# Attention and feed-forward block on eight cores: 21 query projections moved from the first stage into the score stream of head 0

## The diff under test

Blocks 1 to 3 of the query projections keep only pair 0 (heads 0 and 1) in stage 1; the other 3 x 7 = 21 become items of the score stream. The first nine stand at its head, the other twelve before every third score unit of head 0 (which has 68 units), from unit 2 to unit 35. Each is the same eight matmuls into a stream bank, evicted by ScalarE. The query weights stay in memory behind buffers that are written later, and loads that read the moved queries wait for them.

```diff
+LATE = (1, 2, 3)
...
     def block(b):
-        return [("q", b, oc) for oc in range(8)] + [(k, b, g) for g in range(2) for k in ("qa", "qb")]
+        return [("q", b, oc) for oc in range(1 if b in LATE else 8)] + [(k, b, g) for g in range(2) for k in ("qa", "qb")]
...
-    out = [("value", 0, i) for i in range(8)]
+
+    late = [("query", pair, b) for pair in range(1, 8) for b in LATE]
+    out = late[:9] + [("value", 0, i) for i in range(8)]
+    late = late[9:]
...
+        if late and U % 3 == 2:
+            out.append(late.pop(0))
         out.append(("st", U))
...
-            t_pe += 0.48
+            t_pe += 1.8 if stream[i][0] == "query" else 0.48
...
         def load_q(h):
+            if h >= 2:
+                e.wait_ge(s_kev, copied("query", h // 2, LATE[-1]))
...
+            elif STREAM[n][0] == "query":
+                _, pair, b = STREAM[n]
+                for dc in range(8):
+                    ins = e.matmul(bank, WQ[:, dc, pair * 128:(pair + 1) * 128],
+                                   XNQ[:, dc, b * 512:(b + 1) * 512],
+                                   start=(dc == 0), stop=(dc == 7))
+                ins.then_inc(s_kv, 1)
...
+            elif kind == "query":
+                into = QC[:, pair, part * 512:(part + 1) * 512]
...
+            if h == 2 and qb == 0:
+                e.wait_ge(s_kv, PASSED.index(("query", 7, LATE[-1])) + 1)
```

More of the change, by code:

```diff
@@ L74, in place @@
         return at.get(step)
-    while len(pe) < 104 or len(read) < len(pe):
+    while len(pe) < 56 + len(blocks) or len(read) < len(pe):
         options = []
@@ L112, in projection_orders @@
                                                       range(4 * q[1], 4 * q[1] + 4))), 1, "step", q)
-        if done_block < 48:
+        if done_block < len(blocks):
             q = blocks[done_block]
@@ L285, in advance_sp @@
             else:
+                if q[1] >= 2:
+                    if ("query", q[1] // 2, LATE[-1]) not in copied:
+                        return
+                    t_sp = max(t_sp, copied["query", q[1] // 2, LATE[-1]])
                 if q[1] >= 3:
@@ L347, in ready_st @@
                 need.append(mrow.get((h, qb // 2)))
-        elif U >= 2:
+        elif U >= 2 and kind != "query":
             need.append((st if kind == "key" else pv).get(last_of[2 * U - 3]))
@@ L463, in build_program @@
     s_wqt = [sem(f"wqt{i}") for i in range(4)]
-    s_ini, s_qh, s_mrow = sem("ini"), [sem("qh0"), sem("qh1")], sem("mrow")
+    s_ini, s_qh = sem("ini"), [sem("qh0"), sem("qh1")]
+    s_mrow = [sem("mrow0"), sem("mrow1")]
     s_st, s_ex, s_pv, s_yf = sem("st"), sem("ex"), sem("pv"), sem("yf")
@@ L506, in build_program @@
             WKR = sb(p, "wkr_sb", [128, 8, 64], BF16)
-            WQ = sb(p, "wq_sb", [128, 8, 1024], BF16)
             WQR = sb(p, "wqr_sb", [128, 8, 512], BF16)
@@ L511, in build_program @@
             RT = sb(p, "ropetmp", [128, 4, 512], F32)
+            WQ = sb(p, "wq_sb", [128, 8, 1024], BF16)
         with ExitStack() as a:
@@ L517, in build_program @@
             KS = sb(a, "kstage", [128, 2048], BF16)
-            YT = sb(a, "ytok", [128, 2, 16, 128], BF16)
             MX = sb(a, "mx", [128, 16, 4], F32)
@@ L523, in build_program @@
             RY = sb(a, "ry", [128, 2, 4, 2], F32)
+            YT = sb(a, "ytok", [128, 2, 16, 128], BF16)
             W1C = sb(a, "w1c", [128, 6, 8, 128], BF16)
@@ L620, in load_max @@
                            ].rearrange("p (t c) -> p t c", c=128),
-                    in_=M3[:, half, i, :]).then_inc(s_mrow, 16)
+                    in_=M3[:, half, i, :]).then_inc(s_mrow[half], 16)
         def load_keys(pair, half):
@@ L656, in sp_program @@
             e.wait_ge(s_qh[i], 384)
-        e.wait_ge(s_mrow, 1536)
+        for i in range(2):
+            e.wait_ge(s_mrow[i], 768)
         e.wait_ge(s_kd, 448)
@@ L851, in ring @@
             if n >= 2:
-                e.wait_ge({"max": s_mx, "tr": s_m3}.get(RING[n - 2][0], s_kev), COUNT[n - 2])
+                if RING[n - 2][0] == "key":
+                    e.wait_ge(s_kev, copied(*RING[n - 2]))
+                else:
+                    e.wait_ge({"max": s_mx, "tr": s_m3}[RING[n - 2][0]], COUNT[n - 2])
             if RING[n][0] == "max":
@@ L940, in scores_of @@
             if tiles[0][0] == 0 and qb % 2 == 0:
-                e.wait_ge(s_mrow, 48 * (2 * h + qb // 2 + 1))
+                e.wait_ge(s_mrow[qb // 2], 48 * (h + 1))
             for kt, at, w in tiles:
@@ L1074, in stream @@
                 into = KS[:, 512 * (part % 4):512 * (part % 4) + 512]
-                bank = bank[:, :]
+            elif kind == "query":
+                into = QC[:, pair, part * 512:(part + 1) * 512]
             else:
@@ L1242, in split_max @@
             if hd >= 1:
-                e.wait_ge(s_mrow, 48 * (2 * hd + half - 1))
+                e.wait_ge(s_mrow[half], 48 * hd)
             after(e.tensor_scalar(d[:, 0, :], m, -1.0, None, ALU.mult))
```

## The computation

```python
xn = layernorm(x)
q_c, q_r = heads(xn @ Wq, 64), rope(heads(xn @ Wqr, 32))      # 16 heads
latent = xn @ Wkvd                                            # 256 wide
k_c, v = heads(latent @ Wku, 64), heads(latent @ Wvu, 64)
k_r = rope(xn @ Wkr)                                          # shared by the heads
scores = concat(q_c, q_r) @ concat(k_c, k_r).T / sqrt(96)     # causal mask
e = exp(scores - rowmax(scores))
y = (e / (sum(e) + exp(lobo_log))) @ v
h = round8(pwl_gelu(round8(round8(xn @ w1 + b1))))            # to multiples of 2**-8
out = x + y @ Wo + round8(h @ w2 + b2)
```

## Baseline

| | |
|---|---|
| median of 3 runs | 1630.34 us (1623.13 to 1630.99) |
| profiled execution, its own time | 1625.57 us |
| its span, slowest core (6) | 1623.8 us |
| cores, lowest to highest span | 1614.6 to 1623.8 us |
| busy: TensorE / VectorE / ScalarE | 1448.5 / 1253.1 / 1063.0 us (89 / 77 / 65%) |
| chain that ended last: TensorE / VectorE / DMA / issue | 73 / 9 / 8 / 5% of the span |
| stage 2 starts (first key projection on TensorE) | 212.79 us |

### One profiled run, no edit

One profiled execution on the slowest core, in us unless ns is written; L12 is line 12 of the kernel. 1 busy time (PEld: TensorE's weight loads), 2 busy tenths in 40 slices (PEclk: granted clock), 3 DMA queues, 4 the chain that ended last, 5 costly groups with the idle time before them and its releaser, 6 DMA issues.

```text
span 1623.8 us, 36129 instructions; the slowest of 8 cores (1614.6 to 1623.8 us)
## 1 busy us (share of the span) xinstructions
PE 1448.5 (89%) x11209; PEld 787.7 (49%) x11296; DVE 1253.1 (77%) x1651; ACT 1063.0 (65%) x1716; POOL 106.3 (7%) x188
## 2 busy tenths in 40 slices
PE   2779967999999997999999999968999999999997
PEld 2555422555565554555565555543434444444443
DVE  4757368888898987888898888904888888888861
ACT  2433232787787776877787776866767777777720
POOL 1210000000000000000000000001222000000011
PEclk9899977999999999999999999988999999999999
DMA  6981012322424224131230200016777666666675
GB/s 166 190 213 40 14 25 27 63 38 51 71 46 76 38 50 88 29 77 38 50 79 13 48 14 2 15 27 189 204 224 225 190 195 193 188 190 184 193 199 157
DMA packets 86019, 167.29 MB, mean 103 GB/s; under 512 B 28192, under 2 KB 34496, under 8 KB 85248
## 3 DMA queue, kind: packets, MB, share of 16 engines
q1 hardware_dynamic: 65344, 104.03, 22.8%
q0 software_dynamic: 20496, 60.96, 17.9%
HBM read 154.30 MB, written 35.65 MB: 117 GB/s over the span
## 4 chain that ended last, share of the span: by engine, by line
PE 73%; DVE 9%; DMA 8%; issue 5%; ACT 2%; SPq 1%; POOL 1%; DVEq 0%; ACTq 0%; POOLq 0%
PE ps L945 15%; PE ps L868 15%; PE ps L998 12%; PE ps L971 10%; PE ps L915 8%; DMA xts<-xt 4%; PE ps L842 4%; DVE mx L1226 4%; PE ps L832 3%; DMA qh<-m 2%; PE ps L886 2%; PE ps L895 2%; DMA wkr_sb<-wkr 1%; PE ps L821 1%; PE ps L948 1%
## 5 line engine op out<-in xcount | busy, mean ns | idle before, releaser
L1066 ACT ACTIVATE et<-ps 128x512 bf16<-128x512 f32 x1088 | 582.0, 604 | 214.3 <-PE ps L945 142.2
L1226 DVE TENSOR_REDUCE mx<-ps 128x1 f32<-128x1024 f32 (+3 forms) x640 | 645.2, 1057 | 90.8 <-PE ps L868 71.9
L945 PE MATMUL ps<-qh,ka 115*128 115x512 bf16 (+3 forms) x1280 | 397.6, 359 | 18.6 <-DMA qh<-m 15.8
L868 PE MATMUL ps<-ka,qh 112*128 112x512 bf16 (+1 forms) x1152 | 348.5, 383 | 49.2 <-DVE mx L1226 34.4
L971 PE MATMUL ps<-xnTq,w1c 128*128 128x512 bf16 x1003 | 241.8, 382 | 10.6 <-DMA w1c<-w1bf 9.5
L915 PEld LDWEIGHTS ps<-va,et 128*128 128x128 bf16 x4352 | 209.8, 98 | 83.2 <-issue 21.4
L915 PE MATMUL ps<-va,et 128*128 128x65 bf16 x4352 | 241.3, 194 | 4.7 <-issue 2.1
L945 PEld LDWEIGHTS ps<-qh,ka 115*128 115x128 bf16 x1280 | 122.5, 99 | 120.1 <-issue 58.3
L1102 ACT ACTIVATE t<-ps,b1t 128x512 f32<-128x512 f32 x128 | 86.7, 678 | 120.1 <-PE ps L971 120.1
L971 PEld LDWEIGHTS ps<-xnTq,w1c 128*128 128x128 bf16 x1024 | 100.9, 99 | 132.5 <-issue 14.3
L868 PEld LDWEIGHTS ps<-ka,qh 112*128 112x128 bf16 x1152 | 92.0, 98 | 147.2 <-issue 121.5
(11 more groups left out here) (104 smaller groups left out, 1241.7 us busy)
## 6 DMA issues: line engine op xcount, KB each, us to landing
w1c<-w1bf SPq DMA_DIRECT2D x128, 256.0 KB, 4.0
w2c<-w2bf SPq DMA_DIRECT2D x128, 256.0 KB, 3.8
xtile<-xb SPq DMA_DIRECT2D x32, 512.0 KB, 6.9
w1bf<-w POOLq DMA_DIRECT2D x8, 1024.0 KB, 12.1
w2bf<-w POOLq DMA_DIRECT2D x8, 1024.0 KB, 9.3
xts<-xt POOLq DMA_DIRECT2D x32, 256.0 KB, 5.6
rsd<-os POOLq DMA_DIRECT2D x32, 256.0 KB, 4.6
rl<-rsd POOLq DMA_DIRECT2D x32, 256.0 KB, 5.4
```

Source lines behind the costliest of these rows:

```text
L868: ins = e.matmul(bank[:, m:m + wd], QH[0:112, hd % 3, oi * 128:(oi + 1) * 128], KA[0:112, hd % 4, at + m:at + m + wd], start=True, stop=no ...
L945: ins = e.matmul(bank[:, at:at + w], KA[0:115, h % 4, kt * 128:(kt + 1) * 128], QH[0:115, h % 3, q0:q0 + w], start=True, stop=not own)
L1066: e.activation(weights(U)[:, 0:w], bank[:, 0:w], AF.Exp, scale=SCALE96).then_inc(s_ex, 1)
L1226: e.reduce_max(MX[:, oi, at:at + 1], slot(n)[:, 0:w], axis=AX.X).then_inc(s_mx, 1)
```

## Measured

The median went from 1630.66 us (four runs) to 1573.2 us (four runs). The forecast was 1613 us, in a range from 1600 to 1624: the direction was right and the gain more than three times as large.

What follows compares the result with a forecast made beforehand. The prediction took TensorE to bound the end of stage 1 and VectorE's maxima to set the pace between 227 and 287 us. It summed -27 + 2 + 10 - 2 = -17 us, from 1630 to about 1613 us, between 1600 and 1624.

Steps and rivals of the forecast that it cites:

- Stage 1 ends about 27 us earlier: End of stage 1: about 33 us of TensorE work comes off, less 6 us for rotations on VectorE.
- The tail of query projections on TensorE: End of stage 1: projections run until after 200 us, last tile scaled at 154.5; about 33 of 36 us come off.
- the rotations: Stage 1, VectorE: 3.9 us each; those of blocks 1 and 2 move among layer-norm tiles, delaying the last by 6 us.
- Stage 2 gets about 10 us back, in head 0: Stage 2 gets 36 us of queries, mostly where TensorE has room; the last six cost about 10 us.
- Most queries: Stage 2, 227 to 287 us: most of the first nine and six in head 0's first two query blocks fit.
- the last six: Queries falling where TensorE is busy 54.9 of 59 us; they cost 6 x 1.73, about 10 us.
- the granted clock: Maxima's stretch, 227 to 287 us: a busier TensorE may hold a clock above 0.67, counted as 2 us gained.
- the whole forecast of 17: Whole kernel: -27 + 2 + 10 - 2 = -17 us; the 2 is a delay of the first maximum.
- TensorE is full: Where the last six queries fall: TensorE busy 54.9 of 59 us, so they cost about 10 us.

## Afterwards

### Why the prediction was wrong

The main cause of the gain is the order of the engines' instructions in heads 1 to 15, which the change altered without naming it. With the new order alone, and every query still in the first stage, these heads took 708.4 us instead of 760.6, and the kernel 1584.77 instead of 1626.22. With all the moves but the old order they took 761.4 us, and the kernel 1616.3.

- **"Stage 1 ends about 27 us earlier": right.** It ended 28.4 us earlier (214.0 to 185.6, medians of the cores). The tail of query projections on TensorE went, and the rotations held up the last tile by 4.1 us on the median, where 6 had been taken.
- **Stage 2 gets about 10 us back, in head 0: too small.** Most queries were to fill time in which TensorE waits for VectorE's maxima, and only the last six to cost their full time. With all the moves in the old order, which is the case that was priced, head 0 grew by 18.6 us: its maxima were done 11.2 us later after the start of stage 2 (74.9 instead of 63.7), so the queries held up the maxima, where they had been taken to fit. With the old order the moves gave 9.9 us in all, and not 17. In the changed kernel head 0 grew by 17.8 us (114.7 to 132.5). The new order alone, without a query in head 0, also lengthens it, by 8.7 us, since more of head 1's maxima are worked there; how the 17.8 us divide between the two stays open. As forecast, the granted clock rose in the maxima's stretch, from 0.67 to 0.95.
- **The step that failed: a sum without a term for heads 1 to 15.** The prediction costed the 21 queries where they run, and took the other heads as they were. But the queries are items of the stream (scores and weighted sums) that a list scheduler merges with the ring (the row maxima of the next head) when the program is built. It planned their 1.8 us each into head 0, let the ring run on meanwhile, and the ring was then nine items further ahead in heads 1 to 14. Heads 1 to 15 gave 53.6 us, over three times the whole forecast of 17.
- **Why the lead is worth time.** In the old order the maxima of a head's second half were split and loaded just before the scores that need them: from the split to the first of these scores it was 3.3 us in most heads, and TensorE had one score unit and five weighted sums to fill them with, besides ring items that wait for VectorE. In the new order it is 11.2 us, with 17 score units and 15 weighted sums. TensorE's idle time in these heads fell from 57.7 to 22.8 us. With a lead between the two the heads took 729.9 us. With the wait for the loaded maxima taken out of the kernel before, they took 742.9: that wait is a third of the matter, and lay mostly in heads 7, 9, 11 and 15. In a usual head it was worth next to nothing (head 8: 51.1 us with it, 51.0 without it, 48.3 in the new order). The larger part is the pace of VectorE's maxima in an emptied stream, with the lower clock behind it; this is read from what stayed when the wait was gone (22.9 us of waiting for the maxima, a clock of 0.97), and no run took away either of the two alone.
- **The clock went with it.** The granted clock of these heads was 0.97 before and 1.00 after. In head 8 before, TensorE was busy for 0.55 of the two microseconds up to 700 us; the granted clock of the next two was 0.53, close to its lower level of 1.2 GHz, that of the two behind 0.62, and then again 1.00. The Trainium skill ("TensorE: Matmul & The Clock Gate", HAM oscillation) describes waits that recur in each iteration and let the clock fall each time; this trace agrees for 11 of the heads 1 to 15 on the slowest core before, and the clock stayed at 1.00 at this place in all of them on the slowest core after. Busy time fell by 18.4 us with it, of which a part is ring work that moved into head 0; how much is the clock alone was not separated.
- **What could have been read beforehand.** The 59 us around head 0's end (301 to 360 us), in which TensorE is busy for 54.9, were read as "TensorE is full". The 15 later heads had 57.7 us of idle TensorE, with waits that recurred in each head, and the diff changed a duration (0.48 to 1.8 us) in the scheduler that decides about just these waits. How much it would be stayed open: with 0.9 us in place of 1.8 for the later twelve queries the same heads took 22.9 us more (729.9 against 707.0), and with nothing in its place the whole gain was gone.

### What to carry to other kernels

When a diff touches the input of a scheduler that fixes the order of the engines' work, the order is the change: build it, compare the positions of the two streams head by head, and price every stage behind it, not only the one in which work was moved. Where two streams of work depend on each other, look at what lies in the fixed order between the producer's last instruction and its first consumer. The time between them doesn't tell what it is made of: here it was 3.3 us in most heads, about what the load takes, and it stayed 3.2 to 3.4 us in most heads when the scores no longer waited for the load, because TensorE's own items in between waited for VectorE. So take the wait out before it is priced. To separate an order from the work that was moved, run the new order without the moved work and the moved work in the old order.

### What the runs showed of the hardware

A load of three rows of 2 KB each, issued by SyncE right after VectorE's split, took some 3.3 us from the split to its use: in the last head of the changed kernel TensorE waited 1.09 us for it, and the score started 3.35 us after the split. In head 7 of the kernel before it took longer on every core: on the slowest one (at 640 us) its issue took 4.52 us instead of 1.97, TensorE stood for 5.3 us, and that head took 56.5 us, its neighbour 51.0. Why this issue is longer stays open. With the lead of the new order the longest wait of this kind in heads 1 to 15 was 1.1 us on the slowest core.
